# Stores and loads of a cross-product tower in two steps, with a first block of layer 1 run ahead

## What was changed

The store of a unit is cut in two: blocks 0 and 1 (and the repeated block 0) go as soon as the first two thirds of the unit's gathers are in, block 2 when the last third is in. Three of the six large loads wait for the first store alone. Layer 1 of the units in AHEAD (1 to 6 and 8) is cut in two instructions: block 0 is placed a unit earlier, behind the third layer 2 block of the unit before the previous one, and blocks 1 and 2 stay where layer 1 was. SWITCH goes from 8 to 7, the stores are placed by a new table, and TensorE's warm-up waits for the second store of unit 0.

```diff
--- before.py
+++ after.py
@@ -12,13 +12,16 @@
 UNITS = len(SIZES)
 STARTS = [sum(SIZES[:u]) for u in range(UNITS)]
 LAST = UNITS - 1
-SWITCH = 8
+SWITCH = 7
 WARM = 10
 WARM_2 = 3
+AHEAD = (1, 2, 3, 4, 5, 6, 8)
 FIRST_STORES = 3
-EARLY_STORES = {0: 3, 1: 4, 3: 6, 6: 9, 7: 10, 8: 11}
-MID_STORES = {4: 7, 5: 8}
-LATE_STORES = {1: 5, 8: 12, 9: 13, 10: 14, 11: 15, 12: 16, 13: 17, 14: 18}
+FRONT_EARLY = {0: 3, 1: 4, 2: 5, 3: 6, 6: 8, 14: 17, 15: 18}
+FRONT_MID = {4: 7, 6: 9, 7: 10, 8: 11, 9: 12, 10: 13, 11: 14, 12: 15, 13: 16}
+BACK_EARLY = {0: 3, 1: 4, 2: 5, 3: 6, 5: 7, 6: 8, 7: 9, 14: 17, 15: 18}
+BACK_MID = {10: 13, 11: 14, 12: 15, 13: 16}
+BACK_LATE = {7: 10, 8: 11, 9: 12}
 UB = max(SIZES)
 NS = UB // 2 * D
 NU = 2 * NS
@@ -105,9 +108,13 @@
         ids_in, mask_in, w0_in, consts_in, w1_in, w_in = (
             sem("ids_in"), sem("mask_in"), sem("w0_in"), sem("consts_in"), sem("w1_in"), sem("w_in"))
         idx_ready = sem("idx_ready")
-        gathered = [sem("gathered_%d" % u) for u in range(UNITS)]
-        stored = [sem("stored_%d" % u) for u in range(UNITS)]
+        gathered_front = [sem("gathered_front_%d" % u) for u in range(UNITS)]
+        gathered_back = [sem("gathered_back_%d" % u) for u in range(UNITS)]
+        stored_front = [sem("stored_front_%d" % u) for u in range(UNITS)]
+        stored_back = [sem("stored_back_%d" % u) for u in range(UNITS)]
         stored_again = [sem("stored_again_%d" % u) for u in range(UNITS)]
+        ax_first_in = [sem("ax_first_in_%d" % b) for b in range(AXB)]
+        rx_first_in = [sem("rx_first_in_%d" % b) for b in range(RXB)]
         ax_in = [sem("ax_in_%d" % b) for b in range(AXB)]
         rx_in = [sem("rx_in_%d" % b) for b in range(RXB)]
         x0i_in = [sem("x0i_in_%d" % b) for b in range(X0B)]
@@ -136,16 +143,26 @@
             m = SIZES[u] * D
             return x0_rows[u][0:(F + U) * m].rearrange("(f m) -> f m", m=m)
 
-        def store(eng, u):
+        def stored_rows(u):
 
             n = SIZES[u]
             nb = n // BO
-            eng.wait_ge(gathered[u], 16 * I * nb)
             first = STARTS[u] * F // 128
             src = emb[:, first:first + I * nb].rearrange("p (i b) d -> p i (b d)", i=I)
-            dst = x0_rows[u][0:(F + U) * n * D].rearrange("(i p x) -> p i x", i=I + 1, x=nb * D)
-            eng.dma_start(dst[:, 0:I], src).then_inc(stored[u], 16)
+            return x0_rows[u][0:(F + U) * n * D].rearrange("(i p x) -> p i x", i=I + 1, x=nb * D), src
+
+        def store_front(eng, u):
+
+            dst, src = stored_rows(u)
+            eng.wait_ge(gathered_front[u], 16 * 2 * (SIZES[u] // BO))
+            eng.dma_start(dst[:, 0:2], src[:, 0:2]).then_inc(stored_front[u], 16)
             eng.dma_start(dst[:, I], src[:, 0]).then_inc(stored_again[u], 16)
+
+        def store_back(eng, u):
+
+            dst, src = stored_rows(u)
+            eng.wait_ge(gathered_back[u], 16 * (SIZES[u] // BO))
+            eng.dma_start(dst[:, 2], src[:, 2]).then_inc(stored_back[u], 16)
 
         @block.sync
         def _(sp):
@@ -157,23 +174,25 @@
 
                 def by_v(i):
                     src = rows[i * U:i * U + V].rearrange("v (a n) -> v a n", a=1)
-                    sp.dma_start(rx[:, u % RXB, i * m:(i + 1) * m],
-                                 src.to_broadcast([V, U, m])).then_inc(rx_in[u % RXB], 16)
+                    dma = sp.dma_start(rx[:, u % RXB, i * m:(i + 1) * m], src.to_broadcast([V, U, m]))
+                    dma.then_inc(rx_in[u % RXB] if i > 0 else rx_first_in[u % RXB], 16)
 
                 def by_u(i):
                     src = rows[i * U:(i + 1) * U].rearrange("(a u) n -> a u n", a=1)
-                    sp.dma_start(ax[:, u % AXB, i * m:(i + 1) * m],
-                                 src.to_broadcast([V, U, m])).then_inc(ax_in[u % AXB], 16)
-
-                sp.wait_ge(stored[u], 16)
+                    dma = sp.dma_start(ax[:, u % AXB, i * m:(i + 1) * m], src.to_broadcast([V, U, m]))
+                    dma.then_inc(ax_in[u % AXB] if i > 0 else ax_first_in[u % AXB], 16)
+
+                sp.wait_ge(stored_front[u], 16)
                 if u >= RXB:
                     sp.wait_ge(z1_done, u - RXB + 1)
                 by_v(0)
-                by_v(1)
                 if u >= AXB:
                     sp.wait_ge(z2_done, products(u - AXB, I - 1))
-                for i in range(I):
-                    by_u(i)
+                by_u(0)
+                by_u(1)
+                sp.wait_ge(stored_back[u], 16)
+                by_v(1)
+                by_u(2)
                 sp.wait_ge(stored_again[u], 16)
                 by_v(2)
                 if u >= X0B:
@@ -204,25 +223,32 @@
             pool.wait_ge(idx_ready, 1)
             for u in range(UNITS):
                 first = STARTS[u] * F // 128
-                for g in range(first, first + I * SIZES[u] // 16):
+                back = first + 2 * (SIZES[u] // BO)
+                for g in range(first, first + I * (SIZES[u] // BO)):
                     nc.gpsimd.indirect_dma_start(
                         out=emb[:, g, :], out_offset=None, in_=table[:, :],
                         in_offset=bass.IndirectOffsetOnAxis(ap=idx_sb[:, g:g + 1], axis=0),
-                    ).then_inc(gathered[u], 16)
+                    ).then_inc(gathered_front[u] if g < back else gathered_back[u], 16)
 
         @block.vector
         def _(dve):
-            def layer1(u):
-                n = SIZES[u]
-                m = n * I * D
-                dve.wait_ge(rx_in[u % RXB], landed(u, RXB, I))
-                dve.wait_ge(ax_in[u % AXB], landed(u, AXB, I))
-                if u >= 2:
-                    dve.wait_ge(l1_done, u - 1)
-                nc.vector.tensor_tensor(z1[:, u % 2, :, 0:n * D],
-                                        ax[:, u % AXB, 0:m].rearrange("p (i x) -> p i x", i=I),
-                                        rx[:, u % RXB, 0:m].rearrange("p (i x) -> p i x", i=I),
-                                        ALU.mult).then_inc(z1_done, 1)
+            def layer1(u, first=0, end=I):
+
+                m = SIZES[u] * D
+                if first == 0:
+                    dve.wait_ge(rx_first_in[u % RXB], landed(u, RXB, 1))
+                    dve.wait_ge(ax_first_in[u % AXB], landed(u, AXB, 1))
+                    if u >= 2:
+                        dve.wait_ge(l1_done, u - 1)
+                if end == I:
+                    dve.wait_ge(rx_in[u % RXB], landed(u, RXB, I - 1))
+                    dve.wait_ge(ax_in[u % AXB], landed(u, AXB, I - 1))
+                tt = nc.vector.tensor_tensor(
+                    z1[:, u % 2, first:end, 0:m],
+                    ax[:, u % AXB, first * m:end * m].rearrange("p (i x) -> p i x", i=end - first),
+                    rx[:, u % RXB, first * m:end * m].rearrange("p (i x) -> p i x", i=end - first), ALU.mult)
+                if end == I:
+                    tt.then_inc(z1_done, 1)
 
             def layer2(u, i):
                 n = SIZES[u]
@@ -254,15 +280,19 @@
             nc.vector.tensor_tensor(w0_sb[:], w0a_sb[:], w0b_sb[:], ALU.add).then_inc(w0_ready, 1)
 
             layer1(0)
+            if 1 in AHEAD:
+                layer1(1, 0, 1)
             for u in range(UNITS):
                 n = SIZES[u]
                 layer2(u, 0)
                 layer2(u, 1)
                 if u <= SWITCH:
-                    layer1(u + 1)
+                    layer1(u + 1, 1 if u + 1 in AHEAD else 0, I)
                 layer2(u, 2)
                 if SWITCH <= u < LAST - 1:
                     layer1(u + 2)
+                elif u + 2 in AHEAD:
+                    layer1(u + 2, 0, 1)
                 dve.wait_ge(x1_copied, u + 1)
                 nc.vector.reduce_sum(s1[:, STARTS[u] // 2:(STARTS[u] + n) // 2],
                                      x1_sb[:, u % 2, 0:n // 2 * D].rearrange("p (b d) -> p b d", d=D), AX.X)\
@@ -374,7 +404,7 @@
 
             pe.wait_ge(consts_in, 32)
             pe.wait_ge(w0_ready, 1)
-            pe.wait_ge(stored[0], 16)
+            pe.wait_ge(stored_back[0], 16)
             for k in range(WARM):
                 nc.tensor.matmul(ring[:, k % 4, 0:256], eye_sb[:], sel_sb[:].rearrange("p j n -> p (j n)"),
                                  start=True, stop=True)
@@ -497,25 +527,30 @@
             copy(bd[:, :, :, :, FH, :].rearrange("p a q c b -> p (a q c) b"),
                  mask_sb[:].rearrange("p (a b) -> p a b", a=1).to_broadcast([128, 16, GB]))
             for u in range(FIRST_STORES):
-                store(act, u)
+                store_front(act, u)
+                store_back(act, u)
             x1_copy(0)
             for u in range(UNITS):
                 if u >= 1:
                     x2_copy(u - 1)
-                if u in EARLY_STORES:
-                    store(act, EARLY_STORES[u])
+                if u in FRONT_EARLY:
+                    store_front(act, FRONT_EARLY[u])
+                if u in BACK_EARLY:
```

(11 more changed lines are left out.)

## The computation

```python
X0 = stack([tbl_f[ids[:, f]] for f in range(24)], axis=1)     # 512 x 24 x 16
Xk, outs = X0, []
for W in (W0, W1, W2):                                        # 64 outputs each
    Xk = einsum('bfd,bhd,fho->bod', X0, Xk, W.reshape(24, Xk.shape[1], 64))
    outs.append(Xk.sum(axis=2))
h = relu(concat(outs + [dense_ctx]) @ W_top1 + b_top1)
h = relu(h @ W_top2 + b_top2)
y = h @ W_top3
```

## Baseline

| what | value |
|---|---|
| time, median of 3 runs | 202.78 us (202.01 to 208.8) |
| the profiled execution's own time | 202.43 us |
| its span in the trace | 200.6 us |
| busy TensorE (PE) | 177.6 us, 89% |
| busy VectorE (DVE) | 146.0 us, 73% |
| busy GpSimd (POOL) | 101.9 us, 51% |
| busy ScalarE (ACT) | 67.5 us, 34% |
| granted TensorE clock | full (1.0) throughout |
| DMA | 30.70 MB, mean 153 GB/s |

### Profiler output for the unedited kernel

One profiled execution on the slowest core, in us unless ns is written; L12 is line 12 of the kernel. 1 busy time (PEld: TensorE's weight loads), 2 busy tenths in 40 slices (PEclk: granted clock), 3 DMA queues, 4 the chain that ended last, 5 costly groups with the idle time before them and its releaser, 6 DMA issues.

```text
span 200.6 us, 4709 instructions
## 1 busy us (share of the span) xinstructions
PE 177.6 (89%) x1905; PEld 124.6 (62%) x1905; DVE 146.0 (73%) x111; ACT 67.5 (34%) x237; POOL 101.9 (51%) x100
## 2 busy tenths in 40 slices
PE   0098998898979898979999999999999998999995
PEld 0076777776655656646667666666767665676653
DVE  1003889786697979998999999999999978710212
ACT  3000224554314242152434516153452524430220
POOL 3777787777877787878787878750000000000000
PEclk9999999999999999999999999999999999999999
DMA  4367867686699598895995959685799000000000
GB/s 110 79 146 160 218 158 194 166 205 173 181 227 255 117 265 219 233 241 115 246 235 136 255 139 248 176 207 159 205 271 351 22 3 5 0 0 3 0 0 0
DMA packets 33991, 30.70 MB, mean 153 GB/s; under 512 B 14769, under 2 KB 23345, under 8 KB 33970
## 3 DMA queue, kind: packets, MB, share of 16 engines
q1 hardware_dynamic: 20562, 28.56, 50.0%
q0 software_dynamic: 3072, 0.79, 5.8%
q10 hardware_dynamic: 10336, 1.05, 4.2%
HBM read 29.34 MB, written 1.05 MB: 151 GB/s over the span
## 4 chain that ended last, share of the span: by engine, by line
PE 56%; POOL 17%; DMA 9%; issue 8%; DVE 5%; ACT 2%; SPq 1%; ACTq 0%; DVEq 0%
PE x_ps L324 27%; POOL emb L208 17%; PE x_ps L300 6%; PE ring L312 5%; PE ps L358 5%; DVE z L236 4%; DMA ax<-x_rows 4%; PE x_ps L417 3%; DMA x_rows<-emb 3%; PE ps L344 2%; DMA emb<-table,idx_sb 2%; PE ring L372 2%; ACT bd L487 2%; PE x_ps L436 2%; DMA ids_sb<-ids 1%
## 5 line engine op out<-in xcount | busy, mean ns | idle before, releaser
L236 DVE TENSOR_TENSOR z<-ring,ax 128x2048 f32<-128x2048 f32 (+1 forms) x57 | 108.6, 1947 | 16.0 <-PE ring L312 14.5
L208 POOL DMA_INDIRECT emb<-table,idx_sb x96 | 101.7, 1060 | 31.8 <-issue 28.9
L324 PE MATMUL x_ps<-z,w_sb 128*64 128x256 f32 (+1 forms) x912 | 94.6, 349 | 7.7 <-DVE z L236 4.0
L324 PEld LDWEIGHTS x_ps<-z,w_sb 128*64 128x64 f32 x912 | 59.3, 137 | 33.8 <-ACT x_sb L455 8.6
L487 ACT ACTIVATE bd<-ps,mask_sb 128x96 f32<-128x96 f32 (+1 forms) x152 | 36.9, 429 | 9.1 <-issue 9.1
L222 DVE TENSOR_TENSOR z<-ax,rx 128x1536 f32<-128x1536 f32 (+1 forms) x19 | 28.4, 1497 | 13.1 <-DMA rx<-x_rows 13.1
L455 ACT ACTIVATE x_sb<-x_ps 128x256 f32<-128x256 f32 (+1 forms) x38 | 13.6, 363 | 46.9 <-PE x_ps L300 38.6
L300 PE MATMUL x_ps<-z,w_sb 128*64 128x256 f32 (+1 forms) x228 | 24.2, 346 | 0.9 <-DVE z L222 0.9
L455 ACT ACTIVATE g_sb<-ps 128x416 f32<-128x416 f32 (+1 forms) x19 | 8.8, 463 | 41.0 <-PE ps L358 30.3
L312 PE MATMUL ring<-x_sb,sel_sb 32*128 32x256 f32 (+1 forms) x304 | 19.3, 367 | 1.8 <-ACT x_sb L455 1.1
L300 PEld LDWEIGHTS x_ps<-z,w_sb 128*64 128x64 f32 x228 | 15.3, 137 | 6.9 <-DVE z L222 1.9
(11 more groups left out here) (43 smaller groups left out, 50.8 us busy)
## 6 DMA issues: line engine op xcount, KB each, us to landing
rx<-x_rows SPq DMA_DIRECT2D x39, 256.0 KB
ax<-x_rows SPq DMA_DIRECT2D x39, 256.0 KB
rx<-x_rows SPq DMA_DIRECT2D x18, 128.0 KB
ax<-x_rows SPq DMA_DIRECT2D x18, 128.0 KB
emb<-table,idx_sb POOLq DMA_INDIRECT x96, 2.7
w_sb<-w SPq DMA_DIRECT2D x2, 384.0 KB, 4.6
x_rows<-emb ACTq DMA_DIRECT2D x13, 48.0 KB, 5.3
x0i<-x_rows SPq DMA_DIRECT2D x13, 48.0 KB
```

The lines of the kernel that those rows point to most:

```text
L208: nc.gpsimd.indirect_dma_start(out=emb[:, g, :], out_offset=None, in_=table[:, :], in_offset=bass.IndirectOffsetOnAxis(ap=idx_sb[:, g:g + ...
L236: nc.vector.tensor_tensor(z2[:, u % 2, i, 0:J * n * D].rearrange("p (j s n) -> p j s n", j=J, s=2), right[:, :, :, 0:n // 2 * D], left, AL ...
L324: mm = nc.tensor.matmul(x2_ps[s * H:(s + 1) * H, 0:ns], w1_sb[:, i, j], z2[:, u % 2, i, at], start=(i == 0 and j == 0), stop=(i == I - 1 a ...
```

## On the chip

The edit cost 5.1% of the run time.

The changed kernel is slower: 212.37 us median (211.66 to 214.55, 4 runs). Its ratio to the kernel before is 1.051 (95% interval 1.038 to 1.065). The kernel before varies from run to run (201.5 to 209.7 us over all its runs; the median of the four beside the changed kernel was 205.79), some of its runs being in a slower state, so all ratios here are of fast runs alone and say more than the medians.

What follows compares the result with a forecast made beforehand. It took the kernel as bound by the wait for first data, slow units 7 to 9, then TensorE's 8.87 us a unit. Savings 1.7 + 0.6 + 1.4 = 3.7 us from 202.8 gave 199.1; it predicted 199.0 us, between 196.0 and 202.6.

Steps and rivals of the forecast that it cites:

- Two ahead from unit 7 saves 1.4 us: Units 7 to 9: running two ahead earlier gives one unit 8.87 in place of 9.71 us; 1.4 us saved in all.
- The start gives 1.7 us: Unit 0: three of six large loads are sent before the third gather is stored, bytes move earlier; 1.7 us saved.
- Small units give 0.6 us: Six small units: a third of layer 1 leaves the chain, counted as 0.1 us each, 0.6 us saved.
- The strongest way to the other side: Gathers limit supply; ScalarE before copies and VectorE for unit 9 wait, 206 us; chance of over 2% slower 0.07.

## Review

### Why the prediction was wrong

It forecast 199.0 us, a gain of 3.7 added up from a quicker start, a shorter chain in the small units and an earlier switch; the kernel takes 212.4 us. By the two traces layer 2 of unit 18 starts 10.1 us later: 2.1 us gained up to unit 6, 7.0 lost from unit 6 to 9, 5.2 lost from unit 9 to 18. Of the first two figures a part is chance: traces of kernels with the same code up to there differ by 3.9 us up to unit 6 and by 2.6 us (30.07 and 32.64) from unit 6 to 9.

**The main cause is the new store table, which the sum had no term for.** The kernel before issued the stores of units 12 to 18 four units ahead, at the end of unit u - 4 of ScalarE's order; the new table issues them three units ahead, those of 12 to 16 in the main behind the copy of g. This closes a ring: layer 2 of unit 9 at 90.36 us, copy of g and first store of unit 12 at 95.96 (5.6 us), layer 1 of unit 12 at 108.29 (12.3 us for store, loads and landing), layer 2 of unit 11 at 110.30 (2.0 us). That is 19.94 us for two units, 9.97 each, where TensorE alone needs 8.87. In the kernel before the store of unit 12 (85.78 us) had 16.0 us until its layer 1 (101.74), which did not wait. Over all traces the late stores of units 12 to 16 had 10.5 to 13.8 us and each time a wait at the end; those of units 17 and 18, as far ahead but in front of the copy of g, had 14.0 us or more and no wait. From unit 9 to 18 the four kernels with late stores took 84.9 to 86.5 us, the four with early ones 79.6 to 81.7. With only the stores of units 12 to 18 put back the changed kernel took 205.7 us in place of 212.4, ratio 1.006 to the kernel before; with only those made late in the kernel before, that one rose by 4.2 us between the medians and 5.0 between the lowest runs; with the whole new table alone in the kernel before, its ratio was 1.037 (1.017 to 1.057). The loss of the changed kernel takes both this table and the earlier switch, though: with the old table it was 1.011, with the old switch 1.016, with both old 1.004, with both new 1.051. The prediction took the new table for a matter of ScalarE waiting for gathers. It should have asked of each store how long before its layer 1 it is issued, and what now stands in front of it.

**"Two ahead from unit 7 saves 1.4 us": the wrong way round.** The step moved SWITCH from 8 to 7, so that layer 1 of unit 9 is called for a unit earlier, and held that the two-step store just allows its data 6 us earlier. It does not: VectorE waited 4.07 us ahead of layer 1 of unit 9. With SWITCH alone put back to 8 that wait went and the time was 208.2 in place of 212.4 us; with the old store places in both, SWITCH 7 still had a wait of 3.59 us (206.2 us, ratio 1.011), SWITCH 8 none (204.1 us, 1.004; the intervals overlap). In the changed kernel the second store of unit 9 stood behind a copy of ScalarE until 66.35 us; with the old places its last gather landed only after 7.24 us. The traces put layer 2 of unit 9 3.0 us late with SWITCH 7 but the old table, 4.0 with the table alone, 4.9 with both; with 2.6 us of chance in this stretch, and unit 8 of the last one slowed by the clock (below), they do not divide this loss further.

**"The start gives 1.7 us": right mechanism, nothing through.** The first product did start 1.2 us earlier (15.20 for 16.40 us), but layer 2 of unit 0 only 0.2 us (19.25 for 19.46). The step, that three of unit 0's loads can go earlier, overlooked TensorE's warm-up matmuls. The change lets them wait for the second store of unit 0; they start at the same instant in both kernels (10.11 and 10.12 us) and hold TensorE until 17.2 us in the changed one, past the end of the product (16.16); the page before had them in sight as 20 matmuls, 6.8 us in all.

**"Small units give 0.6 us", since a third of layer 1 leaves their chain: not to be told.** The trace after has 2.1 us by unit 6. But kernels with the same code up to there differ by more: 53.25 and 56.86 us in two of them. With the old table and SWITCH 8, the two-step stores and the split together measured 1.004 (0.999 to 1.010), so no gain is shown, and the 2.3 us (1.1%) that the prediction had for start and small units together lie outside the interval.

**The strongest way to the other side**, that gathers limit the supply and ScalarE and VectorE stop for them, was put at 206 us; seven chances in a hundred went to a time over 2% slower, which is more than 206 us. Its wait of VectorE for unit 9 came (4.07 us). But it named the supply as a limit of the gathers; the measured limit was for the most part the place of the stores, with the gathers of unit 12 issued 14 us before its store.

The lower TensorE clock of the profiled execution does not explain the loss. After TensorE had stood idle for 2.41 us (to 79.20), until VectorE's late layer 1 of unit 9, the profile shows the granted clock at 0.81 in the next stretch, then at 0.50 of full speed, 1.2 in place of 2.4 GHz, and at 0.66 from 85 to 88 us; that makes 6.8 us at the lower level (each row's length times its missing share, over 0.5). The columns are the stretch, the busy time of TensorE, its weight loads, VectorE, ScalarE and GpSimd, and then the clock, the DMA share and GB/s:

```profile
77.00:79.00 2.00, 0.00 (x0) 0.00 (x0) 1.61 (x1) 0.22 (x1) 1.46 (x2) 1.00 1.07 264
79.00:81.00 2.00, 1.80 (x12) 0.77 (x12) 2.00 (x3) 0.00 (x0) 1.69 (x2) 0.81 1.08 232
81.00:83.00 2.00, 1.24 (x8) 0.85 (x8) 2.00 (x2) 0.38 (x1) 1.39 (x3) 0.50 1.00 234
83.00:85.00 2.00, 2.00 (x12) 1.22 (x10) 2.00 (x2) 0.00 (x0) 1.65 (x2) 0.50 0.16 22
85.00:88.00 3.00, 3.00 (x32) 2.42 (x30) 3.00 (x3) 0.52 (x1) 2.44 (x2) 0.66 0.13 14
88.00:90.00 2.00, 2.00 (x27) 1.28 (x23) 0.06 (x1) 0.76 (x3) 1.49 (x2) 1.00 0.21 31
```

Sixteen matmuls took 3.68 us there, 1.95 elsewhere. But another run of the same kernel kept the full clock throughout and took 212.17 us, 0.4 us less than the profiled one, so the clock explains next to none of the 5%. The Trainium skill's page "TensorE: Matmul & The Clock Gate", section "Part 1: The HAM clock gate (the "warmup" mystery)", says that the array is throttled by default and that activity releases it; the trace agrees, with the full clock granted again by 88 us, after TensorE had been busy without a gap from 83 us on.

### What to carry to other kernels

Where one in-order queue both issues the transfers and makes the copies that the compute waits for, the place of an issue in that order is a dependency like any other. Take for each transfer the time that it had from its issue to its use where nothing waited (here 16 us and more) and the time that it took where the user stood waiting (here 10.5 to 13.8), compare them with what the new place leaves, and ask if the thing it now stands behind hangs on its own result some units back: if so, the ring's length over the number of units it spans is a pace (9.97 us for the turn shown, 9.57 on the mean from unit 9 to 18), and it is the kernel's pace where it exceeds that of the busiest engine (8.87). And before a consumer is moved a unit earlier, read when its data lands, not only when its engine is idle. Two such steps can cost little apart and much together (1.1% and 1.6% in the changed kernel here, against 5.1%), so each is measured alone and with the other.

### What the runs showed of the hardware

The gathers' time from issue to landing is not fixed: over 96 gathers the smallest, median and largest were 2.3, 2.7 and 3.7 us in the kernel before, 2.3, 3.4 and 5.9 in the changed one, and 2.3, 3.1 and 7.2 with the old store places in the changed kernel, at equal sizes. Within the changed kernel's trace it was 2.3 to 3.5 us from 83 to 88 us, where the DMA engines were 0.1 to 0.2 busy, and 3.1 to 5.9 us from 113 to 118 us, where their share was 1.06. The Trainium skill's page "DMA: Bandwidth & Descriptors", section "Latency and other measured facts", gives the memory's access latency as 0.2 us on average and 2 us at high load, part of every transfer's fixed cost; the trace agrees in direction, but the spread, up to 4.9 us here, is larger than that figure, and no run isolates the cause.

The start of layer 2 of unit 6 lay at 52.98, 53.25 and 56.86 us in three kernels with the same code up to there, so a single trace could not have shown the early gain of this change. Between units 9 and 18 the kernels with late stores took 3.2 to 6.9 us more than those with early ones, in every pairing of the eight traces.
